# A six-stage decoder kernel: closed-form recurrence, warping, ternary and cross attention stages rearranged

**Profile.** The page is one execution under the profiler, slowest core; times in us unless marked ns, Lnnn a source line. Parts: engine busy times, 40 slices in busy tenths (PEclk is TensorE's granted clock), DMA queues, the critical chain, the costliest instruction groups (busy, mean ns, idle before and its releaser), DMA issues.

```text
span 1351.9 us, 16580 instructions
## 1 busy us (share of the span) xinstructions
PE 868.7 (64%) x5725; PEld 542.1 (40%) x5725; DVE 901.3 (67%) x2237; ACT 432.8 (32%) x910; POOL 140.6 (10%) x171
## 2 busy tenths in 40 slices
PE   4730363000333367787888866699978999997878
PEld 2320122000221136777777754322253555554545
DVE  3989875585347747899999989888652544544322
ACT  4310001000002212344444434267735555544222
POOL 3000122000000248000000010000010000000263
PEclk9875595555555576799999985599979999999789
DMA  4000000201100001300000023000044000000020
GB/s 124 1 0 0 0 0 4 21 0 33 16 0 1 0 1 57 38 0 0 0 0 0 0 36 82 24 10 10 6 161 79 0 1 0 1 1 0 14 67 13
DMA packets 38488, 27.13 MB, mean 20 GB/s; under 512 B 14447, under 2 KB 34351, under 8 KB 38259
## 3 DMA queue, kind: packets, MB, share of 16 engines
q1 hardware_dynamic: 37219, 24.89, 8.6%
q0 software_dynamic: 1216, 1.59, 0.4%
HBM read 17.71 MB, written 5.73 MB: 17 GB/s over the span
## 4 chain that ended last, share of the span: by engine, by line
PE 39%; DVE 38%; issue 8%; ACT 8%; POOL 3%; DMA 3%; DVEq 0%; POOLq 0%; ACTq 0%; SPq 0%
PE banks L1976 4%; PE banks L1109 4%; DVE arena L1243 3%; DVE arena L1233 2%; PE banks L2004 2%; PE banks L1600 2%; DVE arena L632 2%; PE banks L2324 2%; PE banks L1089 2%; DVE arena L396 2%; PE banks L2014 2%; PE banks L1527 2%; PE banks L587 2%; ACT arena L2045 1%; DVE arena L631 1%
## 5 line engine op out<-in xcount | busy, mean ns | idle before, releaser
L1109 PE MATMUL banks<-arena 128*128 128x100 f32 x1408 | 181.9, 288 | 21.3 <-ACT arena L1198 21.3
L1109 PEld LDWEIGHTS banks<-arena 128*128 128x128 f32 x1408 | 171.1, 200 | 25.7 <-ACT arena L1198 13.2
L2119 DVE TENSOR_REDUCE arena<-banks 128x1 f32<-128x589 f32 x64 | 49.3, 771 | 113.3 <-PE banks L1977 113.2
L587 PE MATMUL banks<-arena 32*32 32x1 f32 x152 | 19.8, 197 | 136.5 <-DVE arena L671 136.5
L1243 DVE TENSOR_TENSOR_SCAN arena<-arena 128x400 f32<-128x400 f32 x88 | 89.4, 1016 | 3.0
L1776 DVE TENSOR_REDUCE arena<-banks 128x2 f32<-128x1024 f32 x64 | 75.3, 1219 | 14.9 <-PE banks L1527 14.8
L115 POOL TENSOR_TENSOR rstd<-rstd,minus_half 128x8 f32<-128x8 f32 x7 | 11.6, 1652 | 694.2 <-DVE rstd L103 518.1
L1715 ACT ACTIVATE arena<-banks 128x512 f32<-128x512 f32 x128 | 67.1, 604 | 22.9 <-PE banks L1583 22.5
L1976 PE MATMUL banks<-arena 128*128 128x512 f32 x128 | 68.1, 614 | 6.6 <-ACT arena L2045 5.5
L587 PEld LDWEIGHTS banks<-arena 32*32 32x32 f32 x152 | 13.4, 135 | 143.7 <-issue 111.4
L1158 ACT ACTIVATE arena<-banks 128x400 f32<-128x400 f32 x88 | 44.4, 504 | 82.9 <-PE banks L1109 82.5
(11 more groups left out here) (454 smaller groups left out, 1852.3 us busy)
## 6 DMA issues: line engine op xcount, KB each, us to landing
w_m<-in_L_ffn_W_dram SPq DMA_DIRECT2D x2, 2048.0 KB, 11.3
arena<-in_L_ffn_W_dram SPq DMA_DIRECT2D x8, 256.0 KB, 5.9
clus_parts<-arena SPq DMA_DIRECT2D x1, 1536.0 KB, 5.2
w_m<-clus_parts SPq DMA_DIRECT2D x12, 128.0 KB
arena<-clus_parts SPq DMA_DIRECT2D x12, 128.0 KB
w_xWkv<-in_L_xattn_Wkv_dram SPq DMA_DIRECT2D x1, 1024.0 KB
arena<-w_m SPq DMA_DIRECT2D x2, 512.0 KB
arena<-moe_sorted SPq DMA_DIRECT2D x1, 967.5 KB, 5.6
```

The source lines that it names most:

```text
L587: pe.matmul(bank[0][0:32, i - 1:i], A["same16"][0:32, :], A["found"][0:32, i:i + 1], start=True, stop=True).then_inc(m.sem("warp_told"), 1)
L1109: ins = pe.matmul(out[:, four * 4 * CL:(four + 1) * 4 * CL], code[:, 2 * four + late, t], spread[:, p.b, 2 * four + late, :], start=True, ...
```

**Old kernel.**

| what | us |
|---|---|
| median of 3 runs | 1355.17 (1354.8 to 1355.21) |
| the profiled execution: its time, its span | 1353.7, 1351.9 |
| mesa stage, from the first token statistics to the next stage's | 5.00 to 217.94 |
| warping stage | 217.94 to 402.70 |
| ternary stage | 402.70 to 460.46 |
| cross attention stage, from its first statistics to its first transposes of weights p | 997.54 to 1045.35 |
| first time product and scan of the mesa stage | 46.51 |
| the 76 steps of the walk | 346.37 to 393.37 |
| VectorE, ScalarE and TensorE busy | 901.3, 432.8, 868.7 |

**Task.**

```python
# block 1: gated linear attention whose 8x8 matrix per token and head is solved for the query
#   (16 heads of 8; q and k divided by their lengths within a head; H sums f * b * k k^T over time, so it is symmetric;
#   q* = (H + lambda)^-1 q; out = (sum of f * b * v k^T) q*, divided by its root mean square, times norm_weight and a gate)
# block 2: dynamic time warping
def _dtw_cost(D):   # r = d_ij + min(up, left, diag), row by row
...
def _backtrack(R, T1, T2):
    def step(carry, _):
        i, j, done = carry
        ...
        choice = jnp.argmin(jnp.stack([cd, cu, cl]))
        ni = jnp.where(choice <= 1, i - 1, i)
        nj = jnp.where((choice == 0) | (choice == 2), j - 1, j)
# block 3
def _weight_quant(w):
    scale = 1.0 / jnp.clip(jnp.mean(jnp.abs(w)), 1e-05)
    wq = jnp.clip(jnp.round(w * scale), -1.0, 1.0) / scale
    ...
def _act_quant(x):
    scale = 127.0 / jnp.clip(jnp.max(jnp.abs(x), axis=-1, keepdims=True), 1e-05)
    ...
# block 5: x + _L1_xattn_ref(ctx, _layernorm(x), ...); inside, another layer norm
xn = _layernorm(x, gamma_media, beta_media)
ln = _layernorm(latents, gamma_lat, beta_lat)
q = ln @ Wq + bq
kv = jnp.concatenate([xn, ln], axis=1) @ Wkv + bkv
```

**Patch.** Mesa: lengths are formed once per head and token (128 columns) and spread by matmuls with `band`; of the symmetric matrix five wrapped diagonals are computed in place of eight rows; in the output loop the next spread is issued ahead of the sum; ScalarE loads its table for the last square root early. Warping: costs, sums and rows move in pieces, sums during the steps; the pointers are composed to jump two rows, and the walk has 38 steps, the odd rows following in one go. The ternary weights are scaled and quantised in the mesa stage and transposed in the warping stage, where the weights of the cross attention are folded and the context is normalised too. The lower clip of the quantised tokens is dropped, as their scale bounds them. Cross attention: one normalisation with a corrected variance stands for two; the values of the context come first, and the others are interleaved with the first scores. Sixteen more semaphores are cleared at the start of the clustered stage.

```diff
+    if twice:
+        ins = dve.tensor_scalar(m.rstd[:, :], m.meanvar[:, :, 1], 1.0 + EPS, EPS * EPS, ALU.mult, ALU.add)
+    else:
+        ins = dve.tensor_scalar(m.rstd[:, :], m.meanvar[:, :, 1], EPS, None, ALU.add)
+    ins.then_inc(m.sem("variance_ready"), 1)
...
+def head_lengths(pe, m, bank, squares):
+
+    for g in range(G):
+        first = (G - 1 - g) * H
+        ins = pe.matmul(bank[:, 0:P], m.A["window"][:, first:first + P], squares[:, g * P:(g + 1) * P], start=(g == 0), stop=(g == G - 1))
...
+def to_heads(pe, m, values, banks):
+
+    for g in range(G):
+        ins = pe.matmul(m.bank[banks[g // GB]][:, (g % GB) * P:(g % GB + 1) * P], m.A["band"][:, g * P:(g + 1) * P], values,
+                        start=True, stop=True)
...
-    for lhsT in (w["Wq"], w["Wk"], w["Wv"], m.wf_rep, m.wb_rep, w["g1"]):
+    for lhsT in (w["Wk"], w["Wq"], m.wf_rep, m.wb_rep, w["Wv"], w["g1"]):
...
+        if n == 4:
+            tern_weights_summed(pe, m)
+        if n in (4, 6):
+            k_or_q = n // 2 - 2
+            pe.wait_ge(m.sem("mesa_band_made"), 1)
+            pe.wait_ge(m.sem("mesa_projected_read"), 2 * k_or_q + 2)
+            if n == 6:
+                pe.wait_ge(m.sem("tern_vector_done"), W_SCALED)
+            head_lengths(pe, m, bank[k_or_q], A["rhs" if n == 4 else "tmp"]).then_inc(m.sem("mesa_lengths"), 1)
+        if n == 10:
+            pe.wait_ge(m.sem("mesa_lengths_read"), 2)
+            pe.wait_ge(m.sem("mesa_inverted"), 1)
+            to_heads(pe, m, A["inv"][:, 0:S], (0, 1)).then_inc(m.sem("mesa_to_heads"), 1)
...
+    rhs = A["rhs"].rearrange("p (i s) -> p i s", i=DH)
+    for d in range(DIAGS):
+        if d == DIAGS - 1:
+            for half in range(2):
+                act.wait_ge(m.sem("mesa_turned"), 2 * d + half + 1)
+                act.activation(rhs[:, :, half * GB * H:(half + 1) * GB * H],
+                               bank[2 + half][:, :].rearrange("p (s i) -> p i s", i=DH), ACT.Copy
+                               ).then_inc(m.sem("mesa_turned_read"), 1)
         for half in range(2):
-            act.wait_ge(m.sem("mesa_turned"), 2 * j + half + 1)
-            act.activation(mat[:, :, j, half * GB * H:(half + 1) * GB * H],
-                           bank[4 + 2 * (j % 2) + half][:, :].rearrange("p (s i) -> p i s", i=DH), ACT.Copy
-                           ).then_inc(m.sem("mesa_turned_read"), 1)
-    rhs = A["rhs"].rearrange("p (i s) -> p i s", i=DH)
+            act.wait_ge(m.sem("mesa_turned"), 2 * d + half + 1 + 2 * (d == DIAGS - 1))
+            turned = bank[4 + 2 * (d % 2) + half][:, :].rearrange("p (s i) -> p i s", i=DH)
+            ins = act.activation(diagonal(A, d, DH - d, half), turned[:, 0:DH - d, :], ACT.Copy)
+            if 0 < d < DH - d:
+                ins = act.activation(diagonal(A, DH - d, d, half), turned[:, DH - d:, :], ACT.Copy)
+            ins.then_inc(m.sem("mesa_turned_read"), 1)
...
+    own(act.activation(A["lam2"][:, 0:1], m.eps[:, 0:1], ACT.Sqrt))
...
+    tern_weights_vector(dve, own, m)
+
+    for k_or_q in range(2):
+        dve.wait_ge(m.sem("mesa_lengths_read"), k_or_q + 1)
+        length = A["inv"][:, k_or_q * S:(k_or_q + 1) * S]
+        dve.reciprocal(length, length).then_inc(m.sem("mesa_inverted"), 1)
+
+    def scale(x, n, first, ready):
+        dve.wait_ge(m.sem("mesa_to_heads"), n)
+        for half in range(2):
+            h = slice(half * N, (half + 1) * N)
+            ins = dve.tensor_tensor(x[:, h], x[:, h], bank[first + half], ALU.mult)
+        ins.then_inc(m.sem(ready), 1)
+        dve.wait_ge(m.sem(ready), 1)
+
+    scale(A["k"], 1, 0, "mesa_k_ready")
...
+    for j in range(DIAGS):
         if j >= 2:
             dve.wait_ge(m.sem("mesa_turned"), 2 * (j - 1))
-        scan(j).then_inc(m.sem("mesa_scanned"), 1)
+        scan(j, j).then_inc(m.sem("mesa_scanned"), 1)
         dve.wait_ge(m.sem("mesa_scanned"), j + 1)
+        if j == 1:
+            scale(A["q"], 2, 6, "mesa_q_ready")
...
+        if not j:
+            dve.wait_ge(m.sem("mesa_turned_read"), 2 * DIAGS + 4)
+        if j < DH - 1:
+            dve.tensor_tensor(*weighed(A, j, slice(0, MINE)), ALU.mult).then_inc(m.sem("mesa_weighed"), 1)
+        else:
+            for half in range(2):
+                dve.tensor_tensor(*weighed(A, j, slice(half * N, (half + 1) * N)), ALU.mult).then_inc(m.sem("mesa_weighed"), 1)
...
+    dve.wait_ge(m.sem("mesa_rms"), 1)
+    dve.reciprocal(A["inv"][:, 0:S], A["inv"][:, 0:S]).then_inc(m.sem("mesa_o_inverted"), 1)
+    dve.wait_ge(m.sem("mesa_o_to_heads"), 1)
+    for half in range(2):
+        h = slice(half * N, (half + 1) * N)
+        ins = dve.scalar_tensor_tensor(out=gate[:, h], in0=gate[:, h], scalar=m.norm_w[:, 0:1], in1=bank[4 + half],
+                                       op0=ALU.mult, op1=ALU.mult)
+    ins.then_inc(m.sem("mesa_o_normed"), 1)
...
+STORED = (0, 46, 70, 84, STEPS)
+FIRST_STEPS = 12
+EARLY_ROWS = STORED[2] - SEG + 1
...
+    for first, end, loaded in ((0, FIRST_STEPS, "warp_first_cost_loaded"), (FIRST_STEPS, STEPS, "warp_cost_loaded")):
+        for b in range(B):
+            sp.dma_start(cost_w[32 * b:32 * b + SEG, first:end, :], skewed(dram["warp_cost"], b, first, end)
...
+    for k, (first, end) in enumerate(zip(STORED, STORED[1:])):
+        sp.wait_ge(m.sem("warp_stepped"), k + 1)
+        for b in range(B):
+            sp.dma_start(skewed(dram["warp_sum"], b, first, end), sum_w[32 * b:32 * b + SEG, first + 1:end + 1, 1:]
+                         ).then_inc(m.sem("warp_sum_stored"), 16)
+        if k == 1:
+            sp.wait_ge(m.sem("warp_sum_stored"), 32 * 2)
+            sp.wait_ge(m.sem("warp_constants"), 1)
+            sp.dma_start(sums[0:EARLY_ROWS], rows[SEG - 1:SEG - 1 + EARLY_ROWS]).then_inc(m.sem("warp_sum_loaded"), 16)
+            sp.dma_start(above[1:EARLY_ROWS + 1], rows[SEG - 1:SEG - 1 + EARLY_ROWS]).then_inc(m.sem("warp_sum_loaded"), 16)
+    sp.wait_ge(m.sem("warp_sum_stored"), 32 * 4)
+    sp.dma_start(sums[EARLY_ROWS:CTX], rows[SEG - 1 + EARLY_ROWS:SEG - 1 + CTX]).then_inc(m.sem("warp_sum_loaded"), 16)
+    sp.dma_start(above[EARLY_ROWS + 1:CTX], rows[SEG - 1 + EARLY_ROWS:SEG - 2 + CTX]).then_inc(m.sem("warp_sum_loaded"), 16)
...
+                     dram["warp_next"][b, 2::2].rearrange("r (s c) -> s r c", c=WIDE)).then_inc(m.sem("warp_next_loaded"), 16)
...
+    tern_weights_tensor(pe, m)
+    pe.wait_ge(m.sem("warp_cost_ready"), B)
+    perc_fold_tensor(pe, m)
...
+    for n in range(CTX // 2):
+        i = CTX - 1 - 2 * n
         pe.wait_ge(m.sem("warp_found"), n + 1)
-        pe.matmul(bank[0][0:32, i - 1:i], A["same16"][0:32, :], A["found"][0:32, i:i + 1], start=True, stop=True
+        pe.matmul(bank[0][0:32, i - 2:i - 1], A["same16"][0:32, :], A["found"][0:32, i:i + 1], start=True, stop=True
...
+        below, two = bank[4 + b][0:CTX, :], rows("above")[:, b, :]
+        own(dve.scalar_tensor_tensor(out=two[:, 1:N], in0=rows("path")[:, b, 1:], scalar=float(2 * N), in1=below[:, 0:N - 1],
+                                     op0=ALU.mult, op1=ALU.add))
+        own(dve.tensor_tensor(rows("work")[:, b, :], two[:, 0:N], below, ALU.min))
+        own(dve.tensor_tensor(rows("work")[:, b, :], rows("work")[:, b, :], rows("not_left")[:, b, :], ALU.mult))
+        ins = dve.tensor_tensor_scan(rows("sum")[:, b, 0:N], rows("work")[:, b, :], rows("work")[:, b, :], 0.0, ALU.max, ALU.max)
...
+        ins = dve.scalar_tensor_tensor(out=rows("work")[:, b, :], in0=col, scalar=bounds[:, b:b + 1], in1=rows("next")[:, b, :],
+                                       op0=ALU.is_equal, op1=ALU.mult, accum_out=bounds[:, 2 + b:3 + b])
+    ins.then_inc(m.sem("warp_odd_found"), 1)
+    dve.wait_ge(m.sem("warp_odd_told"), 1)
+    own(dve.tensor_tensor(bounds[:, 0:B], bounds[:, 0:B], bank[1][0:CTX, 64:64 + B], ALU.add))
...
+def tern_weights_vector(dve, own, m):
+
+    dve.wait_ge(m.sem("tern_loaded"), 48)
+    for n, w in enumerate(TERNARY):
+        ins = dve.tensor_reduce(m.w_sums[:, n:n + 1], m.w[w][:, :], AX.X, ALU.add, apply_absolute_value=True)
+    ins.then_inc(m.sem("tern_vector_done"), 1)
+    dve.wait_ge(m.sem("tern_w_total"), 1)
+    dve.tensor_scalar(m.w_scale[:, :], m.bank[1][:, 256:259], 1.0 / (INNER * D), 1e-5, ALU.mult, ALU.max
+                      ).then_inc(m.sem("tern_vector_done"), 1)
+    dve.wait_ge(m.sem("tern_vector_done"), W_SCALED)
+    own(dve.reciprocal(m.w_inv[:, :], m.w_scale[:, :]))
+    wide = m.A["mat"][:, 0:3 * INNER]
+    for n, w in enumerate(TERNARY):
+        ins = dve.tensor_scalar(wide[:, n * INNER:(n + 1) * INNER], m.w[w][:, :], m.w_inv[:, n:n + 1], ROUND, ALU.mult, ALU.add)
+    own(ins)
+    own(dve.tensor_scalar(wide, wide, -ROUND, 1.0, ALU.add, ALU.min))
+    for n in range(3):
+        ins = dve.tensor_scalar(quantised_weights(m, n), wide[:, n * INNER:(n + 1) * INNER], -1.0, None, ALU.max)
...
+    own(act.activation(A["silu"][:, 0:1], m.eps[:, 0:1], ACT.Silu))
...
```

(166 more changed lines are left out.)

286 lines of the change are left out of this document (139 added, 147 removed).

**Effect.** Faster: a run takes 7.3% less time than it did.

| | before | changed |
|---|---|---|
| median, us | 1354.99 (1352.87 to 1355.21) | 1254.79 (1252.27 to 1258.62) |
| ratio, 95% interval | | 0.9266 (0.9236 to 0.9296) |
| span of the profiled execution | 1351.9 | 1256.1 |

What follows compares the result with a forecast made beforehand. The chain of waits through VectorE was taken to bound nearly all of the mesa and warping stages. Mesa minus 40, warping minus 29, ternary minus 6 and minus 7, cross attention minus 16: minus 98, 1257 us, range 1242 to 1276.

Steps and rivals of the forecast that it cites:

- The walk in row pairs: Warping stage: half of 76 steps go, each 245 ns of VectorE work plus about as much waiting for TensorE; minus 23 us.
- Transfers in pieces: Warping stage: stores and loads of sums overlap the steps but for the last piece, minus 9; first cost piece and halved pointer load, 7.
- Five diagonals for eight rows: Mesa loop: three of eight products with scans at 3.6 us go, and one late start; q's scaling stays; minus 10 us.
- Ternary stage: Weight part moved away, minus 6 us; one clip and one scale fewer for each of eight groups, table load ahead, minus 7.
- Cross attention: One normalisation instead of two brings tokens 6 us earlier; values overlap the context's part and first scores; together minus 16 us.
- the start of the mesa stage: Mesa reciprocals shrink to 128 columns, so the first scan, at 46.5 us before, can start near 30: minus 16 us.
- the scan loop: Mesa stage: three of eight products with scans and one late start go, q's scaling stays in the loop; minus 10 us.
- the end: End of the mesa stage: reciprocal, table load and square roots give about 6 us.
- the output loop: Mesa stage: the overlapped output loop gives 8 us.

**Why the prediction was right, and where a term of it was not.**

The kernel became 7.3% faster (ratio 0.9266, 0.9236 to 0.9296), 1254.8 us against 1257 forecast. The main cause is that the chain of dependent work on VectorE, with its waits for TensorE and for transfers, was cut in four stages. Five parts were undone, each alone, and each time its stage got longer: by 14.8 us without the walk in row pairs, 13.1 with whole transfers, 11.6 with eight rows of the matrix in place of five diagonals, 6.2 with the ternary weights prepared in their own stage, and 13.8 with the lengths of q, k and the output wide again. Together that is 59.5 of the 95.8 us; the rest is read from the traces alone. TensorE's clock is a small part of it: the places named below where it ran at its full level and not at half come to some 6 us, and the clustered stage gave 3.8 back.

- **The walk in row pairs.** The forecast took half of 76 steps of 0.61 us away and charged 7.5 us for composing pointers and 2.5 for the odd rows. Undone alone, the warping stage grew by 14.8 us. A step's length didn't change (244 ns of VectorE, 0.35 us of waiting for TensorE, where the forecast took the wait as about as long as the work): only the number of round trips counts.
- **Transfers in pieces.** Forecast: 9 us behind the steps, most of 7 ahead of them and in the halved load of the pointers. With whole transfers back the stage grew by 13.1 us. In the trace, the load before the steps fell from 7.7 to 2.8 us, and store with load behind them from 13.6 to 4.5.
- **Five diagonals for eight rows.** Undone alone: 11.6 us, most of it three iterations of 3.65 us. Forecast was 10 for the whole loop, with one late start counted in it and q's scaling against it. In the trace the stretch from the first product to the solve fell by 13.6 us (34.76 to 21.12). The forecast left out the stretch behind the last scan, which went from 4.7 to 1.7 us, as q is now turned to tokens and read ahead of the last diagonal. ScalarE's second copy for each diagonal cost nothing that shows.
- **Ternary stage.** Forecast 6 us for the weights and nothing on the mesa stage. Put back: 6.2 us more and 0.2 us less. The other 6.2 us, for which 7 were forecast (one clip and one scale fewer for each group, a table load ahead), have no run of their own.
- **Cross attention.** Forecast 16, measured 16.6 up to the first heads, from the traces alone: the tokens are normalised and turned 8.8 us into the stage and not 15.9, and from there to the first transposes of p it takes 22.4 us and not 31.9. The forecast gave the earlier tokens to one normalisation in place of two. Before, TensorE was busy folding weights until just as long: the fold's last matmuls (L1911) ended at 1010.8 us, the second normalisation (L106) at 1010.5, and only then came the transposes (L123). So the move of the fold into the warping stage was needed as well; no run separates the two. And some 3.4 of the 16.6 us are the clock: of the 32 passes for the values, 17.21 us before, the first ones ran at half level (granted 0.50 from 1014.0 to 1017.0 us, 4 passes in 2.96 us), while at full level they need about 0.43 us each, 13.8 in all.

TensorE and VectorE before, around the end of the fold:

```profile
1008.16 2.65 PE L1911 MATMUL banks<-x_bias,w_xWo 128*128 128x1 f32 x16
1008.38 2.14 DVE L106 TENSOR_SCALAR xn<-xn,meanvar,rstd 128x128 f32<-128x128 f32 x8 [1.76 <-POOL rstd L115]
1010.67 1.95 PE L123 MATMUL banks<-ident,xn 128*128 128x128 f32 x8
```

**The step that failed is the start of the mesa stage.** The forecast held that narrow reciprocals let the first scan start near 30 us where it had started at 46.5, 16 us less. It started at 36.6, 9.9 less. Left out was TensorE: it works without a gap from 16.7 to 33.8 us on ten projections of 512 columns (two passes each), 32 passes of 128 columns for the lengths and 16 for k's spread, and k can't be scaled before that queue has come to it. With k's spread issued two projections earlier the first scan came 2.3 us sooner, 1.7 of them by the edit. Two more things delay that queue. Its first eight passes of 512 columns took 6.4 us, where eight later ones took 3.4. And it starts behind a slower norm, whose eight VectorE instructions took 4.5 us in place of 3.3, one of them 2.16 us beside a GpSimd instruction of 2.00 us that fills a mask.

The cause given for the early start was wrong too: with the wide lengths and their 6.5 us reciprocal back, the first scan began at 36.1 us, no later. From the traces (no run undoes these two), what brought it forward is that q is put off until behind the second scan, as before VectorE scaled both ahead of the first (from 28.55 us on, about 8.2 us each), and that TensorE no longer waits for GpSimd's masks (its projections started at 18.0 us and now start at 16.7). The narrow lengths pay in q's own scaling (1.3 us for 7.8) and behind the output loop (12.7 us for 18.6). With all wide lengths back the stage took 13.8 us more.

The sum still came out, because other terms of the same stage were too small: the scan loop gave 13.6 and not 10, and the end 8.7 and not 6. At the end the reciprocal gave 5.6, the table load and the square roots 2.2, the new spread cost 2.1, and 1.7 came from the sixteen passes of the output projection, which took 3.80 us at a granted clock of 0.50 behind 10.6 us in which TensorE did nothing, and now 2.07 at 1.00. With wide lengths back they took 3.80 again. Only the output loop, 7.9, was as said. The mesa stage's -40.1 against -40 is thus partly luck.

Two stages moved that the forecast left alone. The heads took 1.1 us less; before, the granted clock of their first 10 us was 0.83, after it was 1.00. The clustered stage, with the same code, took 3.8 us more, and it is TensorE's pace that moved it: TensorE was busy 411.7 us of it before and 415.3 after, VectorE and ScalarE the same within 0.5. At about the same place, 430 us into the stage, TensorE was granted its full level before and a mix of both levels (0.76 of full speed) after, and did 43 passes in 10 us for 55. Stretches of 10 us by window, before and after (us, PE, PEld, DVE, ACT, POOL busy, PEclk, DMA share, GB/s):

```profile
890.50:900.50 10.00, 9.75 (x55) 2.74 (x54) 8.85 (x14) 7.31 (x14) 0.00 (x0) 1.00 0.05 11
```

```profile
809.30:819.30 10.00, 9.67 (x43) 3.01 (x41) 8.68 (x13) 6.73 (x13) 0.00 (x0) 0.76 0.04 10
```

In the profiled runs with whole transfers and with eight rows the clustered stage took 535.7 and 535.9 us, with TensorE busy 407 and 409 us; in the others it took 539.7 to 541.5, with 414 to 416. So this stage moves by 5 us with no edit in it; why the clock falls in one execution and not in another was not tried.

**What to carry to other kernels.**

Count the round trips of a dependent chain, and not only its busy time: where every step waits for the one before, halving the steps or shortening the last transfer is worth its full latency, less what the shortening costs. When a slow VectorE instruction is removed at the head of a stage, add up the in-order queue of the engine that feeds it, here TensorE's, which was the next bound. When two things end at the same time, as the second normalisation and the fold did here, removing one gains nothing; name both. To tell which part of a joint change did what, undo one part at a time and read the stage's length, not the whole time, where an unchanged stage varies by as much as the part is worth. Compare the instructions ahead of the edit too: the same code can run at another pace.

**What the runs showed of the hardware.**

- TensorE passed its first 512-column projections at half pace although the granted clock of that stretch is recorded as 1.00: four passes in 3.75 us from 16.7 us on, and four in 1.88 us from 24.9 us on. When the pace changed varied by execution: the second group of four, the same code, took 2.88 us here and 1.88 in the kernel with row pairs undone, whose first scan came 1.1 us sooner. The Trainium skill, "TensorE: Matmul & The Clock Gate", section "Seeing it yourself", warns that the recorded events of the clock can be unreliable, and this trace is a case of it.
- The eight VectorE instructions that normalise the tokens took 2.14 us with GpSimd idle (ternary stage), and in the mesa stage, where GpSimd fills masks at the same time in both kernels, 3.28 us before and 4.52 after. After, one of them took 2.16 us, beside a GpSimd instruction of 2.00 us (10.95 to 12.95 us). The Trainium skill, "SBUF — State Buffer", section "Who interferes with whom", says that some VectorE instructions, tensor_scalar among them, and GpSimd hold a pair of ports in turn, each for a whole instruction; the trace agrees, with these numbers.
- TensorE's granted clock was 0.50 when it came back from 10.6 us without work at the end of the mesa stage, and the sixteen passes of the output projection took 3.80 us; after 1.5 us without work it was 1.00, and they took 2.07.
- A reciprocal of 1024 columns took 6.55 us where a product of 1024 took 1.22 to 1.24.
